# Graph attention kernel: layer norm later in the step, run ends by one pair of products, keys transposed once, carried row added in SBUF

### Which function is being tuned?

```python
h = jnp.maximum(_layernorm(x), 0.0)
# _gat_conv, twice, each followed by elu:
    h = (x @ W).reshape(n, HEADS, HID)
    a_s = jnp.einsum('nhc,hc->nh', h, att_src)
    a_d = jnp.einsum('nhc,hc->nh', h, att_dst)
    e = jax.nn.leaky_relu(a_s[src] + a_d[dst], NEG_SLOPE)
    m = jax.ops.segment_max(e, dst, num_segments=n)
    ex = jnp.exp(e - m[dst])
    alpha = ex / jax.ops.segment_sum(ex, dst, num_segments=n)[dst]
    out = jax.ops.segment_sum(h[src] * alpha[:, :, None], dst, num_segments=n)
x = x + h
h = jnp.maximum(_layernorm(x), 0.0)
# relational layer
msg = h[src] * edge_weight[:, None]
sums = jax.ops.segment_sum(msg, edge_type * N + dst, num_segments=R * N)
hr = (sums / jnp.maximum(cnt, 1.0)[:, None]).reshape(R, N, C)
out = x + jnp.einsum('rnc,rco->no', hr, weight) + h @ root + bias
```

### Which lines change?

- The norm (`normalise`) of pass n = 1 is moved in each step from the head to behind the three products by weights on VectorE. ScalarE takes the deviation at the head of the next step instead of at the end of the step, and copies the transposed rows after the transposed one-hot; TensorE transposes them between two groups of sums.
- The four products that transpose the ends of runs become two of 40 columns each, and the two that bring maxima back become one, with a new constant matrix.
- The keys are cut once as before, but are now also transposed by TensorE behind the first stage, so that they lie in DRAM in the order in which ScalarE reads them. The load of the long keys is issued late in the first stage, and that of the relation weights in pass n = 0.
- The product on TensorE that added the carried row to the sums in PSUM is gone from passes n = 0 and n = 1; VectorE adds the row to the sums in SBUF at the end of the step (`complete`).

```diff
+KEY_BLOCKS = -(-SHORTS // P)
+KEY_BANKS = ((0, 0, 4), (1, 4, 8), (6, 8, 12), (7, 12, KEY_BLOCKS))
...
-    short_keys = dram("short_keys", ((N_CHUNKS + 1) * P, TILES), I16)
+    short_keys = dram("short_keys", (SHORTS, P), I16)
     yrows = yrel.rearrange("n (r d) -> (n r) d", r=N_REL)
+    chunk_keys = short_keys.rearrange("c p -> (c p)").rearrange("(r q) -> r q", q=TILES)
...
-        end_cuts = bank[3][0:2 * HEADS, P:2 * P]
+        end_cuts = bank[3][32:32 + 2 * HEADS, 0:P]
         back_prev = bank[3][:, 2 * P:2 * P + HEADS]
         back_next = bank[3][:, 2 * P + HEADS:2 * P + 2 * HEADS]
+        back_both = bank[3][:, 2 * P:2 * P + 2 * HEADS]
...
+        long_keys = w_y[:, 0, 0:SHORTS].bitcast(I32)
+        cut_keys = w_y[:, 1, 0:SHORTS]
+        key_rows = onehot_T[:, :, :, :].rearrange("p k t m -> p (k t m)").bitcast(I16)[:, 0:KEY_BLOCKS * P].rearrange("p (b m) -> p b m", m=P)
...
-            sp.dma_start(long_keys.rearrange("p (a t) -> p a t", t=TILES),
-                         records.rearrange("(p a) t -> p a t", p=P)[:, :, 1:TILES + 1]).then_inc(s_ends, 16)
-            for r in range(N_REL):
-                sp.dma_start(wrel[:, :, r, :], Wr[r].rearrange("(k p) n -> p k n", p=P)).then_inc(s_rload, 16)
-            sp.dma_start(wrel[:, :, N_REL, :], root.rearrange("(k p) n -> p k n", p=P)).then_inc(s_rload, 16)
...
+            sp.dma_start(long_keys.rearrange("p (c t) -> p c t", t=TILES),
+                         records.rearrange("(c p) t -> p c t", p=P)[:, :, 1:TILES + 1]).then_inc(s_keys, 16)
...
-            sp.wait_ge(s_short, 1)
-            sp.dma_start(short_keys.rearrange("(p a) t -> p (a t)", p=P), cut_keys).then_inc(s_shorts, 16)
...
-                             short_keys[bass.ds(r0, P), :].rearrange("a b -> (a b)").partition_broadcast(P)
+                             chunk_keys[bass.ds(r0, P), :].rearrange("a b -> (a b)").partition_broadcast(P)
...
+                if n == 0:
+                    full = SHORTS // P
+                    sp.wait_ge(s_shorts, 1)
+                    sp.dma_start(short_keys[0:full * P, :].rearrange("(b q) m -> q b m", q=P), key_rows[:, 0:full, :]).then_inc(s_short, 16)
+                    sp.dma_start(short_keys[full * P:SHORTS, :], key_rows[0:SHORTS - full * P, full, :]).then_inc(s_short, 16)
+                    sp.wait_ge(s_short, 32)
...
+                if n == 0:
+                    for r in range(N_REL):
+                        sp.dma_start(wrel[:, :, r, :], Wr[r].rearrange("(k p) n -> p k n", p=P)).then_inc(s_rload, 16)
+                    sp.dma_start(wrel[:, :, N_REL, :], root.rearrange("(k p) n -> p k n", p=P)).then_inc(s_rload, 16)
...
-                a.activation(far.rearrange("q (t p) -> q t p", p=P), win_keys[:, k, :].rearrange("q (p t) -> q t p", t=TILES),
-                             ACT.Square, bias=minus_rows[:, bass.ds(step, 1)]).then_inc(s.far, 1)
+                a.activation(far[:], win_keys[:, k, :], ACT.Square, bias=minus_rows[:, bass.ds(step, 1)]).then_inc(s.far, 1)
...
-                    a.activation(seq_r[:, :], seq[:, u % 2, P - 1::-1], ACT.Copy).then_inc(s.flip, 1)
+                    a.activation(seq[32:32 + 2 * HEADS, u % 2, 0:P], seq[0:2 * HEADS, u % 2, P - 1::-1], ACT.Copy).then_inc(s.flip, 1)
...
-                    act.wait_ge(s.var, step + 2)
+                    act.wait_ge(s.var, step + 1)
...
                 with act.Fori(0, turns) as i:
                     for u in range(RING):
                         step = i * RING + u
-                        transposed_h(step, u % 2)
+                        if n == 0:
+                            transposed_h(step, u % 2)
+                        else:
+                            deviation(step)
                         share(step, u, ACT_TILES[:2])
                         cuts(step + 1)
                         share(step, u, ACT_TILES[2:]).then_inc(s.share, 1)
@@ -731,6 +755,8 @@
                         if n == 0:
                             product(step, u % 2)
                         transposed_onehot(n, step + 2, u % 2, i * 2 + (u + 2) // 2)
+                        if n == 1:
+                            transposed_h(step, u % 2)
                         exponentials(step + 1, (u + 1) % RING)
                         weights(step)
                         keep_sums(n, step, u)
@@ -738,17 +764,18 @@
                             products(step, u % 2, 0, 1)
                             elu(step)
                             products(step, u % 2, 1, 4)
-                            deviation(step)
...
+            act.wait_ge(s_keysT, 1)
+            for b, b0, b1 in KEY_BANKS:
+                last = a.activation(key_rows[:, b0:b1, :], bank[b][:, 0:(b1 - b0) * P].rearrange("p (b m) -> p b m", m=P), ACT.Copy)
+            last.then_inc(s_shorts, 1)
...
-            def look_up(n, step, u):
+            def look_up(n, step, u, carried=False):
                 s = es[n]
                 pe.wait_ge(s.hotT, step + 1)
                 pe.wait_ge(s.read, step + 1)
+                if n < 2 and carried:
+                    pe.wait_ge(s.scaled, step - 1)
                 if n == 2:
                     pe.wait_ge(s.prep, step * PREP + PREP)
                 nv = 3 * HEADS if n < 2 else 3 * N_REL
@@ -851,7 +884,7 @@
 
             def pick_carried(n, step, u):
                 s = es[n]
-                pe.wait_ge(s.acc, step + 1)
+                pe.wait_ge(s.acc if n == 2 else s.full, step + 1)
...
                 def run_ends_over(step, u):
 
                     pe.wait_ge(s.ends, step + 1)
-                    for q, place in ((1, end_cuts), (0, end_vals)):
-                        t_.matmul(place, run_ends[:, u % 2, q, 0:8], ident[:], start=True, stop=False)
-                        last = t_.matmul(place, run_ends[:, u % 2, q, 8:16], rident[:], start=False, stop=True)
-                    last.then_inc(s.endsT, 1)
+                    place = bank[3][0:32 + 2 * HEADS, 0:P]
+                    t_.matmul(place, run_ends[:, u % 2, 0:40], ident[:], start=True, stop=False)
+                    t_.matmul(place, run_ends[:, u % 2, 40:80], rident[:], start=False, stop=True).then_inc(s.endsT, 1)
 
                 def bring_back(step, u):
                     pe.wait_ge(s.flip, step + 1)
-                    t_.matmul(back_prev, seq[:, u % 2, 0:P], ident[0:2 * HEADS, 0:HEADS], start=True, stop=True)
-                    t_.matmul(back_next, seq_r[:, :], ident[0:2 * HEADS, HEADS:2 * HEADS],
-                              start=True, stop=True).then_inc(s.back, 1)
+                    t_.matmul(back_both, seq[:, u % 2, 0:P], from_both[:, :], start=True, stop=True).then_inc(s.back, 1)
...
                 with pe.Fori(0, turns) as i:
                     for u in range(RING):
                         step = i * RING + u
-                        transpose_h(step, u % 2)
+                        if n == 0:
+                            transpose_h(step, u % 2)
                         run_ends_over(step + 1, (u + 1) % RING)
                         if n == 0:
                             product(step, u % 2)
@@ -920,10 +951,11 @@
                         bring_back(step + 1, (u + 1) % RING)
                         pe.wait_ge(s.rhs, step * parts + 2)
                         add_up(n, step, u, range(*DVE_PARTS[1]))
+                        if n == 1:
+                            transpose_h(step, u % 2)
                         pe.wait_ge(s.share, step + 1)
                         add_up(n, step, u, ACT_TILES)
-                        add_carried(n, step, u)
-                        look_up(n, step + 2, (u + 2) % RING)
+                        look_up(n, step + 2, (u + 2) % RING, True)
...
+            pe.wait_ge(s_short_f, 1)
+            pe.wait_ge(s0.prod, NODE_GROUPS + HALVES)
+            for b, b0, b1 in KEY_BANKS:
+                for k in range(b0, b1):
+                    m = min(P, SHORTS - k * P)
+                    last = t_.transpose(bank[b][0:m, (k - b0) * P:(k - b0 + 1) * P], cut_keys[:, k * P:k * P + m], ident[:])
+            last.then_inc(s_keysT, 1)
             for n in range(2):
+                if n == 1:
+                    pe.wait_ge(s_rload, 16 * (N_REL + 1))
...
-            dve.wait_ge(s_ends, 16 * 3)
+            dve.wait_ge(s_ends, 16 * 2)
...
                 def end_place(u, q):
-                    return run_ends[:, u % 2, q, :].rearrange("p (a b) -> p a b", a=2)[:, :, 0:HEADS]
+                    return run_ends[:, u % 2, :].rearrange("p (a b) -> p a b", a=2)[:, :, 32 * q:32 * q + HEADS]
...
-                    v.tensor_tensor(carry[0:1, 0:HW].rearrange("p (h q) -> p h q", q=HC),
-                                    row[:, 0:HW].rearrange("p (h q) -> p h q", q=HC),
-                                    fac[:].unsqueeze(2).to_broadcast([1, HEADS, HC]), ALU.mult).then_inc(s.carry, 1)
+                    (v.tensor_tensor(carry[0:1, 0:HW].rearrange("p (h q) -> p h q", q=HC),
```

(65 more changed lines are left out.)

### What does the profiler show before the change?

The page is one execution under the profiler, slowest core; times in us unless marked ns, Lnnn a source line. Parts: engine busy times, 40 slices in busy tenths (PEclk is TensorE's granted clock), DMA queues, the critical chain, the costliest instruction groups (busy, mean ns, idle before and its releaser), DMA issues.

```text
span 7010.5 us, 99374 instructions
## 1 busy us (share of the span) xinstructions
PE 5113.0 (73%) x22598; PEld 3355.8 (48%) x22598; DVE 4443.6 (63%) x13323; ACT 3575.8 (51%) x6450; POOL 4747.4 (68%) x5022
## 2 busy tenths in 40 slices
PE   5577777777777578888888888887666666666666
PEld 3344445445445345555555555554444444444444
DVE  5477777777777667666676666665555455555554
ACT  2455555555555456656565666655333333333333
POOL 0477777777777476666666666662777777777776
PEclk9788888888888789999999899898777877787778
DMA  5555555555555466656666666654555555555554
GB/s 125 141 150 148 150 149 148 150 150 148 150 149 147 109 179 190 190 179 190 179 193 183 185 187 185 188 178 142 156 153 150 153 154 152 150 154 154 151 151 139
DMA packets 662639, 1117.97 MB, mean 159 GB/s; under 512 B 270036, under 2 KB 448084, under 8 KB 648916
## 3 DMA queue, kind: packets, MB, share of 16 engines
q0 software_dynamic: 239616, 668.26, 36.6%
q1 hardware_dynamic: 407748, 434.59, 19.5%
q10 hardware_dynamic: 15120, 13.77, 0.6%
HBM read 934.24 MB, written 181.90 MB: 159 GB/s over the span
## 4 chain that ended last, share of the span: by engine, by line
PE 26%; POOL 23%; issue 8%; DVE 5%; ACT 4%; DMA 0%; POOLq 0%; DVEq 0%; SPq 0%; ACTq 0%
POOL shared L577 22%; PE psum L848 11%; PE psum L899 10%; DVE shared L1282 2%; ACT far L634 1%; ACT w_y L699 1%; PE psum L841 1%; PE psum L861 1%; ACT onehot_T L639 1%; PE psum L855 1%; PE psum L870 1%; PE psum L871 0%; DVE run_m L1161 0%; DVE run_f L1160 0%; DVE zz L1158 0%
## 5 line engine op out<-in xcount | busy, mean ns | idle before, releaser
L572 POOL DMA_INDIRECT shared<-node_rows,record x3328 | 3162.3, 950 | 1638.4 <-issue 1005.4
L848 PE MATMUL psum<-shared,onehot 128*128 128x272 f32 (+2 forms) x9984 | 2862.0, 442 | 709.7 <-DVE shared L1366 693.1
L848 PEld LDWEIGHTS psum<-shared,onehot 128*128 128x128 f32 x9984 | 2111.7, 219 | 1266.2 <-DVE shared L1366 746.3
L577 POOL DMA_INDIRECT shared<-relation_rows,row_i x1664 | 1578.9, 949 | 604.0 <-issue 507.1
L634 ACT ACTIVATE far<-win_keys,minus_rows 128x2048 bf16<-128x2048 int16 x317 | 1263.0, 3984 | 53.5 <-DMA win_keys<-short_keys 44.7
L655 ACT ACTIVATE acc_sb<-psum 128x272 f32<-128x272 f32 (+2 forms) x312 | 122.0, 391 | 1954.2 <-PE psum L848 1954.2
L1123 DVE TENSOR_TENSOR onehot<-keyf,psum 128x2048 f32<-128x2048 f32 x315 | 719.1, 2283 | 371.4 <-PE psum L848 371.2
L1282 DVE TENSOR_TENSOR shared<-shared,psum 128x1024 f32<-128x1024 f32 (+1 forms) x624 | 792.5, 1297 | 0.0
L899 PE MATMUL psum<-wrel,w_hT 128*128 128x512 f32 x1696 | 747.1, 593 | 2.6 <-ACT w_hT L689 1.4
L639 ACT ACTIVATE onehot_T<-far,ones 128x2048 bf16<-128x2048 bf16 x317 | 634.6, 2002 | 10.3
L679 ACT ACTIVATE shared<-shared 128x64 f32<-128x64 f32 x2496 | 635.1, 335 | 0.0
(11 more groups left out here) (189 smaller groups left out, 5647.7 us busy)
## 6 DMA issues: line engine op xcount, KB each, us to landing
win_keys<-short_keys SPq DMA_DIRECT2D x320, 512.0 KB, 5.0
relation_rows<-w_y SPq DMA_DIRECT2D x106, 1024.0 KB
shared<-node_rows,record POOLq DMA_INDIRECT x3328
own<-node_rows SPq DMA_DIRECT2D x214, 132.0 KB, 3.0
shared<-relation_rows,row_i POOLq DMA_INDIRECT x1664
node_rows<-w_out SPq DMA_DIRECT2D x106, 132.0 KB
w_x<-in_x SPq DMA_DIRECT2D x107, 128.0 KB, 4.0
h_transposed<-w_hT SPq DMA_DIRECT2D x106, 128.0 KB
```

Source lines behind the costliest of these rows:

```text
L572: g.indirect_dma_start(out=rows[:, u, t, 0:TABLE], out_offset=None, in_=tables[n][:, :], in_offset=bass.IndirectOffsetOnAxis(ap=src_i[:, u ...
L577: g.indirect_dma_start(out=rows[:, u, t, 0:D], out_offset=None, in_=yrows[:, :], in_offset=bass.IndirectOffsetOnAxis(ap=row_i[:, u, t:t + ...
L848: product = t_.matmul(bank[6 + u % 2][:, 0:w], onehot[:, u % 2, t, :], rows[:, u, t, 0:w], start=(t == 0), stop=(t == last))
```

### How long did it take before?

| | before |
|---|---|
| median of 3 runs | 7017.44 us |
| the profiled execution's own time | 7012.42 us |
| span of the profile | 7010.5 us |
| busy share: PE, DVE, ACT, POOL | 73%, 63%, 51%, 68% |
| gathers of passes n = 0 and n = 1 (L572) | x3328: 104 steps of 16 in each pass |
| gathers of pass n = 2 (L577) | x1664, 949 ns each, idle before them 604.0 us, of it issue 507.1 us |
| DVE's wait for the load of the edge records at the start (L996) | 26.7 us |
| POOL's wait before its first gather | 247.4 us |

### What happened to the run time?

Run time went down by 5.1%.

The kernel after takes 6661.93 us (median of 4 runs, 6655.98 to 6665.02) against 7017.45 us before (7017.24 to 7030.54): ratio 0.9488, 95% interval 0.9472 to 0.9504.

The account below looks back on a forecast made before the run. GpSimd's pace bounds passes n = 0 and n = 2, the loop through the other engines n = 1. 104 steps times 2.7 us, about 280 us, plus perhaps 5 us, start about even, gave 6735 us, range 6690 to 6830 us.

Parts of the forecast that it names:

- GpSimd's pace as the floor: Passes n = 0 and n = 2: 16 gathers need 20.0 us per step, untouched; pass n = 1 would fall to 20.0 to 20.3 us.
- about 21 us per step: Pass n = 2: the time per step that the prediction read from the profile's windows before the change.
- the sum: Whole kernel: 104 steps times 2.7 us, about 280 us, perhaps 5 us more, relational pass nothing, start about even.
- Three cuts in one loop: Pass n = 1, loop through VectorE, ScalarE and TensorE: three cuts should bring it from 23.0 to below 20 us per step.
- the norm (3.05 us): Head of each step of pass n = 1: VectorE no longer stands 3.05 us for ScalarE's deviation.
- the contiguous read of the keys: ScalarE, ahead of the look-up and last sums: the read should fall from 3984 ns to near 2002 ns.
- some 2 us of TensorE's work: TensorE in pass n = 1: loses three short products and the carried row, an estimated 2 us of 19.6 us per step.
- half a microsecond for the added row: VectorE, against the cuts: one addition of one row per step, under half a microsecond.
- perhaps 5 us: The 20.1 us pass, n = 0: the change gives perhaps 5 us there.
- about even: Start: the 26.7 us wait for the records goes, the chain of transposing and storing the keys comes.
- The other side: Carried row added last on VectorE closes a 23 us loop in n = 1; about 7060 us; slower by over 0.2%: 0.03.

### Why was the prediction right in direction and too cautious in size?

**The main cause.** The norm moved behind VectorE's three products by weights, with ScalarE's deviation and TensorE's transposes moved to suit, is what made the kernel faster. This move alone took the kernel from 7021.98 to 6706.42 us; the whole change gives 6661.93 us, and the whole change without the move 6932.63 us. Before, the layer norm of pass n = 1 stood at the head of the step and waited 3.05 us for ScalarE's deviation, which ScalarE computed only behind its last copy of TensorE's products; everything that the next sums need stood behind it. With the wait gone the step fell from 22.9 us to the 20.1 us at which GpSimd issues 16 gathers. What each of the three moves gave was not measured apart.

**GpSimd's pace as the floor: right.** The prediction held that passes n = 0 and n = 2 are set by 16 gathers of about 1.25 us, that the change leaves that alone, and that pass n = 1 would fall until it meets the same floor. It did: 20.1 us per step, GpSimd's wait for the parts 0.1 us instead of 3.3. With 13 gathers instead of 16 in that pass the changed kernel took 6438.5 us, 223 us less, so the gathers were the limit and not the loop. The "about 21 us per step" that the prediction read for pass n = 2 came from a window that also held most of the gap before the pass and the end of the kernel; its gathers alone ran at 20.1 us per step (2085.0 us over 104 steps). Nothing in the sum hung on it.

**Three cuts in one loop: one of them did it.** The prediction named three cuts that together should bring the loop below 20 us: the norm (3.05 us), the contiguous read of the keys (2 us) and some 2 us of TensorE's work, against half a microsecond for the added row. The loop did come below 20 us, to 17.9 us, as the changed kernel with 13 gathers shows. TensorE's busy time fell from 19.6 to 17.9 us per step. But the cuts are not worth their own lengths. The read did halve (3984 to 1996 ns), yet alone it made nothing faster (7030.09 against 7021.98 us), and the products with the carried row alone gave 0.6 us per step (6942.67 us). The norm alone brought the loop from 22.9 to 20.0 us: with 13 gathers instead of 16 that kernel still took 6705.6 us. The other two cuts brought it on to 17.9 us, which in the kernel as it stands only makes room under GpSimd. The read halved because the keys now lie in the order in which they are read: before, 2-byte keys were read 16 elements apart, and that took 3984 ns against 2002 ns for the contiguous read of as many one-hot elements. The Trainium skill (SBUF — State Buffer, Door 1: The DMA port swizzle) says that consecutive accesses within one 16-byte line run at full bandwidth and each crossing to a new line pays; a step of 32 bytes crosses each time. By that rule, the trace agrees.

**The size: the step that failed.** The sum had 104 steps times 2.7 us, 280 us, for pass n = 1, "perhaps 5 us" for pass n = 0, nothing for n = 2 and a start "about even". It had no term for the gaps between the passes. Pass n = 1 gave 293 us (2381.7 to 2088.6), 2.8 us per step and 13 us more than its term. All the rest, put at 5 us, measured 54, and that is the term that failed:

- The gap between the last gather of pass n = 1 and the first of n = 2 shrank from 97.8 to 75.5 us. It goes with the norm: 75.0 us with the norm alone, 94.2 us with all but the norm. Before, the loop was the slow part, so GpSimd was ahead of it when it finished, and some four steps of 23 us had still to drain (97.8 / 22.9 = 4.3); when GpSimd sets the pace the others stand close behind it (75.5 / 20.1 = 3.8). Both halves of this show in the kernel with the norm alone: with 13 gathers, where GpSimd is ahead again, the gap was 91.5 us at the same 20.0 us per step, and even without the three missing gathers (3.75 us) that is 12.7 us more than with 16.
- The start was 13.3 us shorter in the two traces compared. Over the eight traces, the four kernels with the later loads and the transposed keys had their first gather at 241.0 to 249.7 us and the four without at 253.3 to 259.5 us, so about 11 us belong to the change. VectorE's first wait fell from 26.7 us, for the edge records, to 7.4 us, for constants; its waits for x rose from 16.9 to 25.3 us (the longest from 1.6 to 10.4), probably because the load of the keys now stands between loads of x. The new chain of transposes and stores of the keys, which was to cancel this, hides behind the first 16 gathers: ScalarE's first wait for keys was 14.4 us, and 18.2 before.
- Pass n = 0 with the gap behind it gave 12.1 us. Of this the gap is 5.0; it was 77.5 to 79.6 us in the four kernels with the old products of the run ends and 62.8 to 74.6 us in the four with the new ones, so a shorter gap belongs to the change. The gathers of the pass took 2084.0 to 2091.3 us with the new products and 2091.1 to 2103.3 us with the old ones, a spread as large as the 7.1 us between the two traces, so whether the change shortened them is not shown.
- Pass n = 2 with the tail gave 6.5 us, and most of that is luck. Its gathers took 2080 to 2082 us in four of the eight traces and 2085 us in the other four, whatever the kernel: 2085.0 us in the changed kernel without the norm's move, 2080.2 us in the kernel with the norm's move alone and 13 gathers in pass n = 1.

The two profiled spans differ by 347 us and the medians by 355, as the profiled run of before (7012.42 us) was 5 us below its median and that of after (6665.02 us) 3 us above. So the 73 us between the forecast of 6735 us and the 6662 us measured are 13 in pass n = 1, 49 outside it, 8 between traces and medians, and 3 of rounding in the forecast. The mechanism, a loop freed down to GpSimd's pace, was right; the terms for the ends of the passes and the start were far too small, and the range, which ended at 6690 us, had no room for them.

**The other side: didn't come.** The prediction's strongest way to no gain was that the carried row, added last on VectorE, would close a new loop of 23 us and give about 7060 us. The addition took 0.42 us, and with the carried row added by VectorE, the new products and no move of the norm, the kernel was faster (6942.67 us), not slower.

### What carries over to other kernels?

When one engine issues at a fixed pace, work out its time per step in every stage first: here the stage above it gained down to it, from 22.9 to 20.1 us per step, and what was cut beyond that bought only room. A wait at the head of a step for something that is needed only at its end is the first thing to move, and it can be worth more than halving the longest instruction of an engine, as here: 316 us against nothing. When a stage turns from bound by the loop to bound by its feeder, count the drain at its end too: here it was 22 us. And compare stretches outside the change over several traces: a few microseconds came and went here with no edit.

### What did the runs show of the hardware?

TensorE's equal products took different times, at different granted clocks. The ten sums at the head of the step, in the kernel after and, below, in the kernel with only the norm moved:

```profile
3508.18 0.65 PE L903 MATMUL psum<-ident,run_ends 128*40 128x128 f32 x2 [2.79 <-DVE run_ends L1201]
...
3509.57 4.77 PE L881 MATMUL psum<-shared,onehot 128*128 128x264 f32 x10 [0.32 <-DVE shared L1327]
```

```profile
3502.46 0.39 PE L876 MATMUL psum<-ident,run_ends 128*8 128x128 f32 x2 [1.04 <-DVE run_ends L1170]
...
3503.85 2.49 PE L854 MATMUL psum<-shared,onehot 128*128 128x264 f32 x10 [0.35 <-DVE shared L1288]
```

Where TensorE had stood 2.79 us for the run ends, ten products took 4.77 us at a granted clock of 0.50, the level of 1.2 GHz; behind a wait of 1.04 us they took 2.49 us at 1.00, the level of 2.4 GHz. (In the kernel after the granted clock was 1.00 while TensorE still worked before the wait, 0.50 from 3509.50 to 3514.40 us, and 1.00 again from 3514.40 to 3520.00 us.) The Trainium skill (TensorE: Matmul & The Clock Gate, What's actually happening) says that the default state is throttled and that activity releases it; the trace agrees. The length of this one wait does not settle it alone. From 3000 to 4020 us, 34 of 51 such groups took 3.5 to 4.8 us in the kernel after, 6 of 51 with only the norm moved, and none of 53 in the kernel after with 13 gathers, where this wait was 0.84 us at most. But in the kernel after, groups behind waits of 1.10 to 1.18 us took 3.8 to 4.2 us and one behind 2.65 us took 2.49 us, while with only the norm moved all groups behind 1.70 us and more took 2.49 us. The granted clock of pass n = 1 was 0.93 in the kernel after, 0.99 with only the norm moved, and 1.00 with the whole change and 13 gathers:

```profile
2500.00:4200.00 1700.00, 1582.38 (x6984) 964.12 (x6983) 1511.20 (x4720) 1140.84 (x2746) 1169.17 (x1231) 1.00 0.71 216
```

So the kernel after, with fewer products than the one with only the norm moved, waits more (107 against 79 us from 3000 to 4000 us, for the run ends and the weighted rows) and runs some of its products at the lower clock. Its TensorE is busy 1605 of 1800 us although 2.2 us per step are to spare. That this cost the changed kernel nothing is seen in its pace, which is GpSimd's.
